# A transformer layer on one core: router and first pairs reordered ahead of the loop, experts first in the last period

**Profile.** How to read it: one execution, slowest core, us unless ns; L and a number is a source line. 1 busy time by engine, 2 the same in 40 slices (tenths; PEclk the granted TensorE clock), 3 DMA queues, 4 the chain that set the end, 5 groups by cost and what they waited for, 6 DMA issues and landing times.

```text
span 811.0 us, 11198 instructions
## 1 busy us (share of the span) xinstructions
PE 733.2 (90%) x3522; PEld 425.2 (52%) x3522; DVE 468.5 (58%) x1249; ACT 451.5 (56%) x901; POOL 395.2 (49%) x258
## 2 busy tenths in 40 slices
PE   2647779999999999999999999999999999999993
PEld 1524645546555555655465655556555556555441
DVE  5676556465656556565656565665556465656422
ACT  2433346665665566666656556666665666654450
POOL 1020236465463736374655647373647455474561
PEclk9957679999999999999999999999999999999996
DMA  5172350624426080806254261808071533517104
GB/s 151 33 185 50 69 128 1 140 63 91 105 54 148 7 190 1 194 10 145 51 112 92 60 136 25 178 1 195 1 166 37 115 81 82 108 27 163 23 3 111
DMA packets 42039, 71.57 MB, mean 88 GB/s; under 512 B 6747, under 2 KB 27995, under 8 KB 41980
## 3 DMA queue, kind: packets, MB, share of 16 engines
q1 hardware_dynamic: 35324, 66.00, 35.5%
q0 software_dynamic: 6144, 4.72, 3.5%
q10 hardware_dynamic: 512, 0.13, 0.1%
HBM read 14.17 MB, written 5.65 MB: 24 GB/s over the span
## 4 chain that ended last, share of the span: by engine, by line
PE 83%; DVE 9%; DMA 3%; POOL 2%; issue 1%; ACT 1%; DVEq 0%; ACTq 0%; SPq 0%; POOLq 0%
PE AV L474 18%; PE SM L441 12%; PE ST L456 9%; PE ST L457 9%; PE XB L409 6%; PE XB L483 4%; PE XB L369 4%; PE XB L419 3%; PE XB L518 3%; PE XB L371 3%; PE XB L370 3%; PE XB L501 2%; PE ST L462 2%; DVE SM L955 2%; DVE silu_work L1108 1%
## 5 line engine op out<-in xcount | busy, mean ns | idle before, releaser
L1249 POOL TENSOR_TENSOR prob_sums<-prob_sums,probs 128x1024 f32<-128x1024 f32 (+3 forms) x112 | 212.4, 1896 | 130.9 <-ACT probs L768 104.7
L441 PE MATMUL SM<-KM,QM 96*128 96x512 f32 (+3 forms) x384 | 169.9, 454 | 10.5 <-DVE row_max L955 5.5
L955 DVE CUSTOM_DVE_ANT_0 SM<-SM,causal_of_max 128x128 f32<-128x128 f32 (+3 forms) x256 | 126.9, 497 | 89.2 <-PE SM L441 85.7
L768 ACT ACTIVATE probs<-ST 128x512 f32<-128x512 f32 (+3 forms) x320 | 131.9, 461 | 49.4 <-PE ST L462 32.3
L958 DVE TENSOR_REDUCE row_max_halves<-SM 128x1 f32<-128x512 f32 x128 | 88.5, 691 | 97.9 <-PE SM L441 95.5
L456 PE MATMUL ST<-cross 128*128 128x512 f32 (+3 forms) x384 | 141.2, 374 | 2.4 <-DMA QM<-minus_max_row 1.3
L457 PE MATMUL ST<-QM,KM 97*128 97x512 f32 (+3 forms) x384 | 134.3, 356 | 0.0
L441 PEld LDWEIGHTS SM<-KM,QM 96*128 96x128 f32 x384 | 73.9, 197 | 114.1 <-issue 56.9
L456 PEld LDWEIGHTS ST<-cross 128*128 128x128 f32 x384 | 75.6, 197 | 39.2 <-issue 22.5
L1215 POOL TENSOR_TENSOR qk_lo<-qk,qk_hi 128x1024 f32<-128x1024 f32 x32 | 75.9, 2372 | 30.4 <-ACT qk_hi L699 30.4
L409 PE MATMUL XB<-qk_sq,consts 128*128 128x512 f32 x128 | 70.9, 645 | 19.9 <-DVEq L1000 10.8
(11 more groups left out here) (142 smaller groups left out, 1137.6 us busy)
## 6 DMA issues: line engine op xcount, KB each, us to landing
cross<-qk_hi SPq DMA_DIRECT2D x64, 256.0 KB
cross<-qk_lo SPq DMA_DIRECT2D x64, 256.0 KB, 6.6
KM<-qk_hi SPq DMA_DIRECT2D x32, 256.0 KB, 3.6
QM<-qk_hi SPq DMA_DIRECT2D x32, 256.0 KB, 5.2
w_gate_up<-in_gup SPq DMA_DIRECT2D x16, 192.0 KB
w_raw<-in_w SPq DMA_DIRECT2D x16, 128.0 KB, 6.7
w_down<-in_dwn SPq DMA_DIRECT2D x16, 96.0 KB
token_table<-attn_out_T SPq DMA_DIRECT2D x1, 1280.0 KB, 5.7
```

The source lines that it names most:

```text
L441: mm(SM[:, g % 2, 0:w], QM[b][0:MROW, a, ib * P:(ib + 1) * P], KM[b][0:MROW, a, j0:j0 + w], start=True, stop=True).then_inc(S["max_scores" ...
L768: fn(probs(s, i)[:, a, :], ST[:, a, 0:w], ACT.Exp).then_inc(S["probs_ready"], 1)
L955: v.tensor_tensor_reduce(SM[:, g % 2, 0:w], SM[:, g % 2, 0:w], causal[:, CH - w:CH], 1.0, NEG, ALU.add, ALU.max, o).then_inc(S["max_taken" ...
L1249: g_.tensor_tensor(sums, sums, probs(s, i), ALU.add).then_inc(S["sums_added"], 1)
```

**Timings so far.**

- time, median of 3: 814.41 us
- profiled execution: its time / span: 812.84 us / 811.0 us
- PE / DVE / ACT / POOL busy: 90% / 58% / 56% / 49%
- PE busy of 10 us, from 30, 40, ... 100 us on: 3.79, 6.30, 1.89, 6.91, 6.83, 6.40, 9.42, 5.90
- granted TensorE clock there: 0.90, 0.67, 0.50, 0.56, 0.95, 0.67, 0.52, 0.82
- PE busy, 780 to 790, 790 to 800, 800 to 811 us: 10.00, 6.25, 1.97
- one POOL tensor_tensor of 128x1024 (L1215): 2372 ns

**Task.**

```python
def _L0_attn_ref(x, Wq, Wk, Wv, Wproj, q_rms_w, k_rms_w, omega, u):     # x (2, 1024, 128), 16 heads of 64
    q, k, v = ((x @ W).reshape(B, T, H, D) for W in (Wq, Wk, Wv))
    q, k = _rmsnorm(q, q_rms_w), _rmsnorm(k, k_rms_w)
    omega_eff = jax.nn.softplus(omega) * slopes
    u_n = u / jnp.maximum(jnp.linalg.norm(u, axis=-1, keepdims=True), U_L2_EPS)
    gate = jax.nn.softplus(jnp.einsum('bthd,hd->bht', k, u_n) / math.sqrt(D))
    bias = -dist[None, None] * omega_eff[None, :, None, None] * gate[:, :, None, :]   # dist = max(i - j, 0)
    bias = jnp.where(causal[None, None], bias, -jnp.inf)
    scores = jnp.einsum('bihd,bjhd->bhij', q, k) * scale + bias
    y = jnp.einsum('bhij,bjhd->bihd', jax.nn.softmax(scores, axis=-1), v).reshape(B, T, H * D)
    return y @ Wproj

def _L0_ffn_ref(hidden_states, gate_weight, gate_up_proj, down_proj):   # 32 experts, top 8, capacity 128, F = 96
    probs = jax.nn.softmax(x @ gate_weight.T, axis=-1)
    topw, topi = jax.lax.top_k(probs, TOP_K)
    topw = topw / topw.sum(-1, keepdims=True)
    pos = (jnp.cumsum(oh, axis=0) * oh).sum(-1) - 1                     # oh: one-hot of the choices
    buf = jnp.zeros((E, CAPACITY, H)).at[flat_e, pos].set(flat_x, mode='drop')
    gate, up = jnp.split(jnp.einsum('ech,efh->ecf', buf, gate_up_proj), 2, axis=-1)
    eo = jnp.einsum('ecf,ehf->ech', jax.nn.silu(gate) * up, down_proj)
    return (eo.at[flat_e, pos].get(mode='fill', fill_value=0) * flat_w[:, None]).reshape(N, TOP_K, H).sum(1)

xn = _layernorm(x)
out = x + _L0_attn_ref(xn, ...) + _L0_ffn_ref(xn, ...)
```

**Change tried.**

- In the prologue the values of the first two pairs (`values(-2)`, `values(-1)`) are computed after the first norm product of pair 0, into `AV` instead of `XB`, and are copied out by ScalarE instead of VectorE.
- The scaling of pair 0's keys comes ahead of the router's `weights`; `gate_bias(0)` comes between two halves of `counts`.
- The projections of pair 1 are computed before the first maximum; its norms, its scaling and its gate come between earlier maxima.
- In the last period the experts' three steps come at chunks 0, 1 and 3 instead of 2, 6 and 10, with their parts on ScalarE and VectorE, and all additions of probabilities are on VectorE.
- The projections, additions and transposes back of the last pair go by halves, and the final sums of the first two quarters come before the second half is normalised.

```diff
@@ -76,11 +76,13 @@
           ("nk0", 2), ("nk1", 2), ("mgu", 0), ("nq0", 2), ("nq1", 2), ("gate", 2), ("sum0", 0), ("mrow", 1), ("meo", 0),
           ("k0", 3), ("k1", 3)]
 USES = {"va": NPAIR - 2, "vb": NPAIR - 2}
-ORDER = [(_n, 0) for _n in PREP + ["gate", "aug"]] + [(_n, 1) for _n in PREP]
-ORDER += [("mrow", 0), ("gate", 1), ("va", -2), ("vb", -2), ("va", -1), ("vb", -1), ("k0", 2), ("k1", 2)]
-for _s in range(NPAIR):
+ORDER = [(_n, 0) for _n in PREP + ["gate", "aug"]] + [(_n, 1) for _n in PREP + ["gate"]]
+ORDER += [("mrow", 0), ("k0", 2), ("k1", 2)]
+for _s in range(NPAIR - 1):
     ORDER += [(_n, _s + _d) for _n, _d in PERIOD if 0 <= _s + _d < USES.get(_n, NPAIR)]
-ORDER += [("sum1", NPAIR - 1), ("pr0", NPAIR - 1), ("pr1", NPAIR - 1)] + [("ft", _g) for _g in range(4)]
+LAST = NPAIR - 1
+ORDER += [("mx", LAST), ("mgu", LAST), ("sum1", LAST - 1), ("meo", LAST), ("pr0", LAST - 1), ("pr1", LAST - 1),
+          ("sum0", LAST), ("pr0", LAST), ("sum1", LAST), ("ft", 0), ("ft", 1), ("pr1", LAST), ("ft", 2), ("ft", 3)]
 PLACE = {_u: _k for _k, _u in enumerate(ORDER)}
 assert len(PLACE) == len(ORDER)
@@ -395,11 +397,16 @@
                 if s % 2 == 0 and h == 0:
                     pe.wait_ge(S["wv_hi_ready"], m + 1)
                     pe.wait_ge(S["wv_lo_ready"], m + 1)
-                o = spare(("va", "vb")[h], s)
+                if s < 0:
+                    k = 2 * (s + 2) + h
+                    wait(pe, S["v_ready"], k - 1)
+                    o = AV[:, k % 2 * CH:(k % 2 + 1) * CH]
+                else:
+                    o = spare(("va", "vb")[h], s)
                 for j in range(2):
                     at = batch(2 * m) * T + (4 * (s % 2) + 2 * h + j) * P
                     last = mm3(o[:, 2 * j * P:2 * (j + 1) * P], xh[:, at:at + P], xl[:, at:at + P], vh[:, :], vl[:, :])
-                last.then_inc(S["spare_ready"], 1)
+                last.then_inc(S["v_psum" if s < 0 else "spare_ready"], 1)
             def head_norm(p, t):
@@ -485,6 +492,8 @@
             def moe_step(s, step):
                 b = s % 2
+                if s == LAST:
+                    step = {0: 2, 1: 6, 3: 10}[step]
                 if step == 2:
                     pe.wait_ge(gather_in[b], 32 * (s // 2 + 1))
                     o = spare("mx", s)
@@ -509,13 +518,21 @@
                                   start=True, stop=True)
                     last.then_inc(S["spare_ready"], 1)
-            def project_out(p):
-
-                pe.wait_ge(S["y_ready"], 2 * p + 2)
+            def project_out(p, c):
+
+                pe.wait_ge(S["y_ready"], 2 * p + c + 1)
                 pe.wait_ge(S["wp_in"], 16 * (p + 1))
-                for c in range(2):
-                    o = spare(f"pr{c}", p)
-                    mm(o, wp[:, :], Y[:, c * CH:(c + 1) * CH], start=True, stop=True).then_inc(S["spare_ready"], 1)
+                o = spare(f"pr{c}", p)
+                mm(o, wp[:, :], Y[:, c * CH:(c + 1) * CH], start=True, stop=True).then_inc(S["spare_ready"], 1)
+
+            def transposed_back(g):
+
+                pe.wait_ge(S["proj_added"], (NPAIR, NPAIR, 2 * NPAIR - 1, 2 * NPAIR)[g])
+                o = spare("ft", g)
+                for j in range(4):
+                    t = 4 * g + j
+                    last = nc.tensor.transpose(o[:, j * P:(j + 1) * P], acc[:, t * P:(t + 1) * P], ident)
+                last.then_inc(S["spare_ready"], 1)
             pe.wait_ge(S["consts_ready"], 1)
@@ -541,6 +558,9 @@
             project(0, 1)
             project(0, 0)
             head_norm(0, 1)
+            for k in (-2, -1):
+                values(k, 0)
+                values(k, 1)
             head_norm(0, 0)
             pe.wait_ge(S["selr_ready"], 1)
@@ -554,25 +574,22 @@
                 last.then_inc(S["selT_psum"], 1)
             gate(0, range(TB))
             bias_rows(0)
+            project(1, 1)
+            project(1, 0)
             pe.wait_ge(S["selT_done"], 4)
             pe.wait_ge(S["rows_in"], 16 * 8)
             for g in range(6):
                 max_chunk(0, g)
-            project(1, 1)
-            project(1, 0)
+            head_norm(1, 1)
             for g in range(6, 12):
                 max_chunk(0, g)
-            head_norm(1, 1)
+            head_norm(1, 0)
             for g in range(12, 18):
                 max_chunk(0, g)
-            head_norm(1, 0)
+            gate(1, range(TB))
             for g in range(18, 24):
                 max_chunk(0, g)
             max_row(0)
-            gate(1, range(TB))
-            for k in (-2, -1):
-                values(k, 0)
-                values(k, 1)
             project(2, 1)
             pe.wait_ge(S["ones_ready"], 1)
@@ -604,40 +621,38 @@
                         project(s + 2, 0)
                     if i == 2 and s > 0:
                         row_sums(s - 1, 1)
-                    if i == 2:
+                    if i in ((0, 1, 3) if s == LAST else (2, 6)):
                         moe_step(s, i)
                     if i == 4 and s > 0:
-                        project_out(s - 1)
+                        for c in range(2):
+                            project_out(s - 1, c)
+                    if i == 6 and s == LAST:
+                        row_sums(s, 0)
+                    if i == 8 and s == LAST:
+                        project_out(s, 0)
                     if i == 5 and prep:
                         values(s, 1)
                         head_norm(s + 2, 1)
-                    if i == 6:
-                        moe_step(s, i)
                     if i == 7 and prep:
                         head_norm(s + 2, 0)
                     if i == 8 and prep:
                         gate(s + 2, range(TB))
                     if maxima:
                         max_chunk(s + 1, maxima[-1])
-                    if i == 9:
+                    if i == 9 and nxt:
                         row_sums(s, 0)
                     if i == 10 and nxt:
                         max_row(s + 1)
-                    if i == 10:
                         moe_step(s, i)
                     if i == 11 and s + 3 < NPAIR:
                         project(s + 3, 1)
             values_product(NPAIR - 1, NC - 1)
-            row_sums(NPAIR - 1, 1)
-            project_out(NPAIR - 1)
-
-            pe.wait_ge(S["proj_added"], 2 * NPAIR)
-            for g in range(4):
-                o = spare("ft", g)
-                for j in range(4):
-                    t = 4 * g + j
-                    last = nc.tensor.transpose(o[:, j * P:(j + 1) * P], acc[:, t * P:(t + 1) * P], ident)
-                last.then_inc(S["spare_ready"], 1)
+            row_sums(LAST, 1)
+            for g in range(2):
+                transposed_back(g)
+            project_out(LAST, 1)
+            for g in range(2, 4):
+                transposed_back(g)
@@ -662,7 +677,9 @@
             def split_values(m):
                 act.wait_ge(S["wv_in"], 32 * (m + 1))
-                if m > 0:
+                if m == 1:
+                    act.wait_ge(S["v_psum"], 4)
+                elif m > 1:
                     act.wait_ge(S["spare_ready"], use("vb", 2 * m - 3)[1])
                 fn(vh[:, :], vraw[:, :], ACT.Copy).then_inc(S["wv_hi_ready"], 1)
@@ -802,6 +819,11 @@
             square(0, 0)
             split_weights(1)
             inverse_rms(0, 1)
+            for k in range(4):
+                act.wait_ge(S["v_psum"], k + 1)
+                fn(V[0][:, :, 2 * k:2 * k + 2, :, :].rearrange("p k t a d -> p k t (a d)"),
+                   AV[:, k % 2 * CH:(k % 2 + 1) * CH].rearrange("p (t k x) -> p k t x", t=2, k=2), ACT.Copy
+                   ).then_inc(S["v_ready"], 1)
             inverse_rms(0, 0)
             act.wait_ge(S["wts_ready"], 1)
             round_off(0, 1)
@@ -813,12 +835,12 @@
                 square(1, t)
             split_weights(2)
             inverse_rms(1, 1)
-            inverse_rms(1, 0)
             act.wait_ge(S["rows_in"], 16 * 8)
             round_off(1, 1)
-            max_row(0)
+            inverse_rms(1, 0)
             softplus(1)
             round_off(1, 0)
+            max_row(0)
             split_values(1)
             take_projection(2, 1)
@@ -837,15 +859,17 @@
                         square(s + 2, 1)
                     if i == 2 and s > 0:
                         inverse_sums(s - 1, 1)
-                    if i == 2:
+                    if i == (0 if s == LAST else 2):
                         take_gathered(s)
+                    if i == 1 and s == LAST:
+                        silu(s)
                     if i == 3 and prep:
                         square(s + 2, 0)
                     if i == 4 and s + 3 < NPAIR:
                         split_weights(s + 3)
                     if i == 5 and prep:
                         inverse_rms(s + 2, 1)
-                    if i == 6:
+                    if i == 6 and nxt:
                         silu(s)
                     if i == 6 and s % 2 == 1 and s + 3 < NPAIR:
```

(87 more changed lines are left out.)

**Estimate beforehand.** The prediction took TensorE (90% busy) to bound the periods, with the change acting only in the prologue and the end. Savings of 14 us and 8.5 to 9 us, together 23, gave 814.4 - 23 = 791.4; forecast 791.5 us, range 784 to 800.

**Outcome.** Change in run time: -4.9%.

The kernel after takes 773.62 us (median of 4 runs, 771.86 to 781.96); the kernel before took 814.07 us over its 4 runs beside it. The ratio is 0.9512, 95% interval 0.9429 to 0.9595: 40.5 us less. The profiled execution took 772.29 us, its span 770.5 us.

A forecast was written before the change was run, and what follows sets the result against it.

The forecast's parts named there:

- Direction: Whole kernel: faster by over 1% with chance 0.95, within 1% 0.03, slower 0.02.
- two of the terms: Prologue and end: 14 us saved in the first, 8.5 to 9 us in the second, together 23 us.
- The step that failed: Periods between prologue and end: they keep their work and the banks alternate as before; no gain counted there.
- The prologue: Before the full periods: 3 + 4 + 9, less 2 for the gate among the maxima, 14 us saved.
- The part of 3 us ahead of the maxima: Prologue: counts come forward by an estimated 2 us, and interleaving them with the bias fills about 1 us.
- The part of 9 us for gate and value copies: Prologue, before the last searches: gate and copies leave; most of 10.7 us goes, gate bias stays.
- The part between: Prologue maxima: VectorE's 4.07 us idle during pair 1's projections saved as 4 us, less 2 us for the gate.
- The end: After the last row sums: scatters and load lie under the scores, about 8 us remain; 8.5 to 9 us saved.
- The slower side: Value copies delay pair 0's norm, VectorE stands at a scatter or the final load: 824 us without overlap; slower 0.02.

**Why the prediction was wrong: a third part of the gain was not seen.**

The change made the kernel 40.5 us faster, 814.07 to 773.62 us, where 23 us were forecast. Direction and two of the terms held. The step that failed is the statement that the periods between the prologue and the end keep their work, which put their share of the gain at nothing: they keep their work, but not its order.

1. **The bank wait in every period, forecast at nothing, measured at 13.3 to 14.3 us.** In chunk 7 VectorE multiplied the expert's hidden rows behind the second maximum, and held until then the PSUM bank that TensorE's norm product of the next queries needs. TensorE, busy in 97.8% of the time from 130 to 700 us, stood 0.78 us at it and took 2.92 us for four products that take 1.88 us without the wait. The change moves these two multiplications one maximum forward. With that edit alone in the kernel before, it took 800.41 us against 813.68 us; with it alone undone in the kernel after, 787.57 us against 773.62 us. The interval between two periods' expert products was 43.34 and 43.41 us on the mean with the edit in these four kernels, and 44.43 us in both without it. With the edit and the old prologue or the old end put back it was 43.82 and 43.67 us, at a lower clock; the shortest interval was 42.54 to 42.56 us in all four kernels with the edit, and 43.56 and 43.58 us in the two without. A different way of filling the gap, with the multiplications left late and half a norm product issued later on TensorE, took the wait for that bank down from 33.3 to 2.4 us (matmuls and weight loads together) and brought 5.7 us, at a lower clock. This is the main cause of the surplus. The profile page of the kernel before had the row for it: TensorE's norm products (L409) have 19.9 us of idle time before them, 10.8 us of it ended by the line where VectorE releases that bank (L1000), 0.77 us in each of 14 periods. The prediction spoke of what the change moves in the prologue and the last period only, though the diff moves `expert_hidden` for all periods, and the list of changes ahead of the diff leaves it out as well.
2. **The prologue, forecast at 14 us, measured at 14.3 us** in the two profiles: the first expert product moved from 128.55 to 114.26 us. Two of the forecast's parts held. The part of 3 us ahead of the maxima measured 2.6 us: the second norm started 2.6 us sooner and ran at full clock, and VectorE's maxima started at 59.83 instead of 62.44 us. The part of 9 us for gate and value copies taken out from behind the maxima measured 9.6 us. The part between did not hold: 4 us were to be saved where VectorE stood idle in the maxima and 2 us lost to the gate among them, but from the first maximum to the end of maxima and scaling it takes 26.0 us in both kernels, where VectorE's two long idle stretches were 4.07 us (behind the projections) and 3.22 us (behind a norm) before and are 3.13 us (behind a norm) and 3.53 us (behind the gate) after. In its place came 2.1 us that were not forecast, from the start of the last searches to the first expert product (29.2 to 27.1 us); TensorE's granted clock was 0.62 from 109 to 119 us before and 1.00 at the like place, 97 to 107 us, after. So it was in part luck that the sum came out at 14 us. The first expert product also moves from kernel to kernel with the same prologue: it came at 111.59, 114.26 and 114.73 us with the new one, and at 128.10 to 130.93 us with the old one. With the old prologue put back the kernel took 792.66 us, 19.0 us more than with the new one; in the profiles 14.4 us came before the first expert product, and 5.2 us in 13 intervals with a lower granted clock.
3. **The end, forecast at 8.5 to 9 us, measured at 9.6 us.** With the old last period and end put back the kernel took 783.25 us, and its final sums again waited 7.39 us for the load from DRAM. The runs alone hardly part it from the kernel after, which took 771.86 to 781.96 us; the profiles do. From the first scores of the last period to the end it was 48.7 us and is 39.2 us, 9.5 us less. The mechanism was the one forecast: from the start of the last row sums to the end of the last final sum it was 16.9 us and is 7.8 us, where about 8 us were forecast.
4. **The slower side** that the prediction named did not come up. TensorE stood 1.63 us at ScalarE's first copies of the values, yet the norm behind them started 2.6 us sooner than before, and the first final sum waited 1.92 us, for TensorE, not for a transfer.

The two profiles, whose spans are 40.5 us apart, add up. The first expert product comes 14.3 us sooner, the 13 intervals behind it are 13.2 us shorter in all, the next one, from period 13 to 14, is 2.64 us shorter, the way from there to the last period 0.8 us, and the end 9.5 us. Of the 2.64 us, 1.08 us are the bank wait of the fourteenth period, as that interval is 38.33 us with the multiplications put back late and 37.25 us with them early; so the bank wait is 14.3 us of the 40.5 us. The other 1.56 us come where the kernel before had a lower clock (0.79 from 714 to 722 us) and the kernel after had not. From 130 to 700 us the clock favoured neither: 1 less the clock adds up to 11.9 us in both.

How the wait arises is as the Trainium skill tells in "Trainium Architecture — The Big Picture", section "Inside one NeuronCore": each engine runs its own stream of instructions, and they meet only at semaphores. The trace agrees: the sigmoid was there at 176.14 us, the bank came free at 179.0 us, and of the 2.9 us between only 0.9 us are the work on the rows, the other 2.0 us VectorE's own order.

**What to carry to other kernels.**

Look for the waits of the busiest engine in its full stretches too, by line and releaser: 0.8 us of waiting in a period that looks full, 1.0 us of time in each of 14 periods, was a third of all the gain here. Where two engines share few banks, an operation that gives a bank back goes ahead of the ones that wait for something else; here the order on VectorE, 58% busy, set the time of TensorE, 90% busy. And in a large diff, ask of every line that moves whether it moves in the loop or only at its ends, and count the loop's lines times their periods first. Check a sum term by term even where it comes out right: the prologue's did, with one part missing and another in its place.

**What the runs showed of the hardware that was not expected.**

Inside the full periods TensorE's clock falls to its lower level now and then, with no idle time of TensorE shown before it. The windows of the kernel after, TensorE alone (busy us, granted clock, share of the DMA engines, GB/s):

```profile
164.00:168.00 4.00, 4.00 (x28) 1.00 0.00 0
168.00:172.00 4.00, 4.00 (x12) 0.57 0.02 4
172.00:176.00 4.00, 4.00 (x30) 1.00 0.00 0
```

What it did before it fell is in its timeline:

```profile
165.21 1.85 PE L426 MATMUL XB<-u_pair,qk 128*128 128x2 f32 x16
...
168.33 1.95 PE L481 MATMUL AV<-probs,values 128*64 128x512 f32 x4
```

Sixteen products of two columns each, the gate, and then the four value products take 1.95 us instead of 1.08 us. The period with this stretch has an interval of 43.90 us, its neighbours 42.61 and 42.54 us: some 1.3 us for one fall from 2.4 to 1.2 GHz. The chain lists them:

```profile
114.26 1.08 PE XB L510 x8
...
156.87 1.08 PE XB L510 x8
...
200.77 1.08 PE XB L510 x8
...
243.31 1.09 PE XB L510 x8
```

In the kernel before the intervals with a fall are 45.15 to 45.18 us and the others 43.56 to 43.62 us, 1.6 us apart.

The Trainium skill, "TensorE: Matmul & The Clock Gate", section "HAM oscillation — how this bites in real kernels", has a clock that falls while TensorE waits for transfers; here the row shows 4.00 of 4.00 us busy before the fall. 7 of the 13 intervals of this profile are 43.9 us or longer, and each of them has one such fall, 10.0 to 11.5 us behind its expert product, so right behind the gate; the other 6 are 42.61 us or shorter and have none. But the gate is in all of them. In period 0 the same products are followed by value products at full clock:

```profile
122.61 1.84 PE L426 MATMUL XB<-u_pair,qk 128*128 128x2 f32 x16
...
125.73 1.08 PE L481 MATMUL AV<-probs,values 128*64 128x512 f32 x4
```

So the gate products alone do not decide it; whether they have a part in it was not tested, and why only some periods have a fall stays open. The falls also go with the spread between runs of one kernel: of the four runs of the kernel after, the one with a mean clock of 0.942 took 781.96 us, and the three with 0.954 to 0.957 took 771.86 to 774.95 us.
